# A graph, mixer and expert layer on one core: the first twelve node tiles through all eight experts, the rest routed in six parts

**Trace summary.** How to read it: one execution, slowest core, us unless ns; L and a number is a source line. 1 busy time by engine, 2 the same in 40 slices (tenths; PEclk the granted TensorE clock), 3 DMA queues, 4 the chain that set the end, 5 groups by cost and what they waited for, 6 DMA issues and landing times. The chain is left out here.

```text
span 5082.6 us, 65499 instructions
## 1 busy us (share of the span) xinstructions
PE 3664.3 (72%) x20724; PEld 3186.0 (63%) x20724; DVE 1835.7 (36%) x5362; ACT 1476.5 (29%) x3684; POOL 3705.7 (73%) x3855
## 2 busy tenths in 40 slices
PE   6977776666666666665777664588768877787896
PEld 5866765555555555554556542487658767677786
DVE  7723224444444444442444321123112312222444
ACT  4711112222222222221222100144324333343332
POOL 2277777777777777776777777777777777777786
PEclk8988886666666666665666555599769978888998
DMA  4533332233223323323233223466546646666987
GB/s 145 161 102 109 107 98 84 86 88 88 86 86 91 87 86 90 88 85 107 79 89 92 79 76 93 119 191 187 173 123 197 189 144 184 182 180 189 240 219 186
DMA packets 494615, 646.32 MB, mean 127 GB/s; under 512 B 130888, under 2 KB 403559, under 8 KB 493895
## 3 DMA queue, kind: packets, MB, share of 16 engines
q1 hardware_dynamic: 336580, 372.13, 24.5%
q0 software_dynamic: 157696, 269.98, 19.4%
HBM read 474.54 MB, written 166.74 MB: 126 GB/s over the span
## 5 line engine op out<-in xcount | busy, mean ns | idle before, releaser
L650 POOL DMA_INDIRECT gathered_rows<-g_table,idx x3328 | 3164.8, 951 | 1019.8 <-issue 1012.3
L669 PE MATMUL bank<-onehot,gathered_rows 128*128 128x80 f32 x6656 | 1554.1, 344 | 1197.1 <-DMA gathered_rows<-g_table,idx 1174.1
L669 PEld LDWEIGHTS bank<-onehot,gathered_rows 128*128 128x128 f32 x6656 | 1264.0, 244 | 1536.9 <-DMA gathered_rows<-g_table,idx 1017.4
L713 DVE TENSOR_TENSOR aggT<-aggT,bank 128x80 f32 x416 | 98.9, 238 | 1170.3 <-PE bank L669 1159.8
L1779 PE MATMUL bank<-nodes,aggT 128*125 x1984 | 499.5, 396 | 13.2 <-ACT aggT L1832 8.3
L1779 PEld LDWEIGHTS bank<-nodes,aggT 128*125 128x125 f32 x1984 | 370.2, 197 | 65.2 <-issue 17.7
L1832 ACT ACTIVATE aggT<-bank,work 128x125 f32<-128x125 f32 x992 | 280.0, 368 | 366.7 <-PE bank L1794 291.8
L1794 PE MATMUL bank<-work,aggT 128*128 128x125 f32 x1984 | 287.9, 306 | 41.4 <-ACT aggT L1832 36.6
L1794 PE MATMUL bank<-work,nodes 128*128 128x125 f32 x1984 | 283.5, 303 | 37.2 <-ACT aggT L1832 36.9
L690 DVE TENSOR_TENSOR onehot<-bank,dstT 128x1280 f32<-128x1280 f32 x208 | 308.3, 1482 | 0.2 <-issue 0.2
L1945 POOL DMA_INDIRECT onehot<-expert_out_rows,slots x200 | 253.9, 1269 | 74.6 <-issue 56.2
(11 more groups left out here) (185 smaller groups left out, 4666.0 us busy)
## 6 DMA issues: line engine op xcount, KB each, us to landing
gathered_rows<-g_table,idx POOLq DMA_INDIRECT x3328, 2.5
aggT<-in_ffn_W SPq DMA_DIRECT2D x100, 512.0 KB
nodes<-in_ffn_W SPq DMA_DIRECT2D x91, 512.0 KB
expert_in_rows<-zeros SPq DMA_DIRECT2D x124, 250.0 KB
work<-expert_in_rows SPq DMA_DIRECT2D x124, 224.0 KB
expert_out_rows<-aggT SPq DMA_DIRECT2D x124, 224.0 KB
xnT_tiles<-gathered_rows SPq DMA_DIRECT2D x50, 250.0 KB, 2.8
more<-xnT_tiles SPq DMA_DIRECT2D x100, 125.0 KB, 2.2
```

The costliest lines, as they stand in the source:

```text
L650: nc.gpsimd.indirect_dma_start(self.rows[:, k, :], None, table, bass.IndirectOffsetOnAxis(ap=idx[par][:, e:e + 1], axis=0)).then_inc(got[k ...
L669: mm = nc.tensor.matmul(window[w][:, 0:SPAN], self.rows[:, k, :], onehot[par][:, e, :], start=(e % WIN == 0), stop=(e % WIN == WIN - 1))
```

**Old kernel.**

- median of three: 5090.26 us (5086.98 to 5096.22)
- the profiled execution, its own time: 5084.4 us
- its span: 5082.6 us
- TensorE busy: 3664.3 us (72%)
- VectorE busy: 1835.7 us (36%)
- ScalarE busy: 1476.5 us (29%)
- GpSimd busy: 3705.7 us (73%)
- mean granted TensorE clock: 0.753 of full

**Reference program.**

```python
edge_index = jnp.stack([src, dst])
xn = _layernorm(x)
x = x + gnn(xn, edge_index) + mix(xn)      # two GCN layers (256-128-256); linear attention, MLP, two layernorms
xf = _layernorm(x)                         # the expert layer
_, idx = jax.lax.top_k(xf @ Wg + bg, 2)
mf = jax.nn.one_hot(idx, 8).sum(axis=-2)
h = gelu(einsum('td,edh->teh', xf, W1) + b1[None])     # D 256, E 8, H 512
y = einsum('teh,ehd->ted', h, W2) + b2[None]
x = x + einsum('ted,te->td', y, mf)
```

**Change tried.** The first twelve node tiles are no longer routed. Their turned, normalised rows are kept in a table; from step 27 on a new rider, Dense, runs each pair of them through all eight experts, one expert a stage, a stage every 11 slots, 48 stages, and adds each expert's output, times the node's 0 or 1 for it, to x2 in place; then it stores the pair as output. The other 88 tiles are routed in parts of 22, 20, 18, 14, 8 and 6; a part of T tiles has 2T + 7 slot tiles, 218 in all. Slot tiles start at step 62 and follow each other after 4 slots up to step 108, then after 5. The last part's rows for the scatter have buffers of their own.

```diff
-ROUTED_AT = [31, 53, 73, 87, 99, 107]
-SCATTERED_AT = [34, 56, 76, 90, 102]
-EXPERTS_AT = [42, 64, 83, 99, 111, 122]
+DENSE, DENSE_AT, DENSE_SLOTS = 12, 27, 11
+ROUTED_AT = [41, 61, 79, 93, 101, 107]
+SCATTERED_AT = [44, 64, 82, 96, 103]
+EXPERTS_AT = [62, 75, 88, 101, 108, 114]
...
-PART_TILES = [24, 22, 20, 14, 12, 8]
+PART_TILES = [22, 20, 18, 14, 8, 6]
...
+        if e == 15 and live(tn, 0, DENSE):
+            sp.wait_ge(s["xmT"], tn + 1)
+            sp.dma_start(k.d_xmT[tn:tn + 1, :, :].rearrange("a p f -> (a p) f"),
+                         self.xmT.rearrange("p k n -> p (k n)")).then_inc(self.xmT_saved, 16)
...
+class Dense(Rider):
...
+        self.at = {DENSE_AT * k.EPT + g * DENSE_SLOTS: g for g in range(self.stages)}
...
+    def pe(self, pe, n, par, r, e):
+        k, s, mm = self.k, self.s, self.k.nc.tensor.matmul
+        g, pair, x = self.due(n, e, 7)
+        if g is not None:
+            pe.wait_ge(s["hT"], (g + 1) * k.HC)
+            if g > 0:
+                pe.wait_ge(s["added"], 4 * g)
+            for b in range(2):
+                for c in range(k.HC):
+                    last = mm(self.ybank[0:P, b * k.C:(b + 1) * k.C],
+                              self.hT[g % 2][:, (2 * c + b) * P:(2 * c + b + 1) * P],
+                              k.W2e[:, (x * k.HC + c) * k.C:(x * k.HC + c + 1) * k.C], start=(c == 0),
+                              stop=(c == k.HC - 1))
+            last.then_inc(s["y"], 1)
+        g, pair, x = self.due(n, e, 0)
+        if g is not None:
...
+            pe.wait_ge(self.W1_in[g % 2], g // 2 * 16 + 16)
...
+            for half in range(2):
+                for c in range(2 * half, 2 * half + 2):
+                    for a in range(2):
+                        last = mm(self.hbanks[half][:, c % 2 * 2 * P:(c % 2 + 1) * 2 * P],
+                                  self.W1[g % 2][:, a * k.H + c * 128:a * k.H + (c + 1) * 128],
+                                  self.xT[pair % 2][:, :, a, :], start=(a == 0), stop=(a == 1))
+                last.then_inc(s["h"], 1)
...
+        self.late = [rows(take) for _ in range(k.parts[-1][1] // 2)]
...
+            for i in range(k.slot_tiles[part] - 1):
...
-                at += 5
-                if at % k.EPT == 15 and at < STREAMED_TO * k.EPT:
-                    at += 1
+                at += 4 if at < STREAMED_TO * k.EPT else 5
```

More of the change, by code:

```diff
@@ L198, in allocate @@
         self.d_xnT = self.dram("xnT_tiles", [NT, 128, 2 * P])
+        self.d_xmT = self.dram("xmT_tiles", [DENSE, 128, 2 * P])
         self.d_xmix = self.dram("xmix_rows", [self.N, C])
@@ L207, in allocate @@
         self.slot_pairs = [sum(self.slot_tiles[:p]) // 2 for p in range(len(PART_TILES))]
-        assert sum(PART_TILES) == NT and all(tiles % 2 == 0 for tiles in PART_TILES)
+        assert DENSE + sum(PART_TILES) == NT and all(tiles % 2 == 0 for tiles in PART_TILES)
         self.eid = self.sb("tile_expert", [1, sum(self.slot_tiles) // 2 * 4], I32)
         self.d_xs = [self.dram(f"expert_in_rows{k}", [n * P, C]) for k, n in enumerate(self.slot_tiles)]
-        self.d_ys = [self.dram(f"expert_out_rows{k}", [n * P, C]) for k, n in enumerate(self.slot_tiles)]
+        self.d_ys = [self.dram(f"expert_out_rows{k}", [(n - 1) * P, C]) for k, n in enumerate(self.slot_tiles)]
         self.phase_sems = []
@@ L1321, in __init__ @@
             "brought", "gnn", "x2", "stats", "var", "ln", "rstd", "xm", "xm_turned", "xmT", "score", "scored")}
+        self.xmT_saved = k.sem("gate_xmT_saved")
         self.x_in, self.x2_st, self.xm_st = ([k.sem(f"gate_{n}{b}") for b in range(2)]
@@ L1411, in act @@
                 act.wait_ge(s["score"], tn)
+            if 0 < tn <= DENSE:
+                act.wait_ge(self.xmT_saved, 16 * tn)
             nc.scalar.activation(self.xmT, self.turn[:, 0:2 * P].rearrange("p (k n) -> p k n", k=2),
@@ L1466, in __init__ @@
         self.grids = take(4 * most * NE)[0:P]
+        self.marks = k.work[0:P, 1500:1500 + DENSE * NE]
+        self.marked = k.sem("route_marked")
+        assert DENSE <= most
         assert most_slots * NE <= 4 * most * NE and NE <= most
@@ L1492, in dve @@
     def dve(self, dve, n, par, r, e):
+        if (n, e) == (DENSE_AT - 1, 3):
+            self.choose_first(dve, None)
+        if (n, e) == (DENSE_AT - 1, 10):
+            self.choose_second(dve, None)
+            mark = self.views(None)[3][3]
+            self.k.nc.vector.tensor_copy(self.marks.rearrange("p (n e) -> p n e", e=self.k.NE), mark).then_inc(self.marked, 1)
         for part, at in enumerate(ROUTED_AT):
@@ L1509, in views @@
         k = self.k
-        first_tile, NT = k.parts[part]
+        first_tile, NT = (0, DENSE) if part is None else k.parts[part]
         nodes = slice(first_tile, first_tile + NT)
@@ L1605, in dve_end, with __init__, due, wait_done @@
         dve.wait_ge(self.routed, self.parts)
+class Dense(Rider):
+    def __init__(self, k, gate, routes, mixer, out):
+        self.k, self.gate, self.routes, self.mixer, self.out = k, gate, routes, mixer, out
+        self.s = {n: k.sem("dense_" + n) for n in ("h", "hT", "y", "added")}
+        self.W1_in, self.xT_in, self.x2_in, self.stored = ([k.sem(f"dense_{n}{b}") for b in range(2)] for n in (
+            "W1_in", "xT_in", "x2_in", "stored"))
+        W = 2 * P
+        columns = lambda flat: flat.rearrange("p (b a n) -> p b a n", b=2, a=2)
+        self.xT = [columns(k.work[:, 1000:1000 + 2 * W]), columns(k.work[:, 3700:3700 + 2 * W])]
+        self.hT = [k.work[:, at:at + k.HC * W] for at in (0, 2700)]
+        self.acc = [hot[:, :, :].rearrange("p a b -> p (a b)")[0:P, k.EPT * SPAN:k.EPT * SPAN + 2 * k.C].rearrange(
+            "p (b c) -> p b c", c=k.C) for hot in k.onehot]
+        take = k.carve(k.nodes1[:, k.nodes1_left:])
+        self.W1 = [take(2 * k.H) for _ in range(2)]
+        self.ybank, self.hbanks = k.bank[3], k.bank[5:7]
+        self.pairs = DENSE // 2
+        self.stages = self.pairs * k.NE
+        self.at = {DENSE_AT * k.EPT + g * DENSE_SLOTS: g for g in range(self.stages)}
+        assert DENSE_AT > mixer.at + mixer.tiles + 1
+        assert max(self.at) + 14 < EXPERTS_AT[0] * k.EPT - 14
+    def due(self, n, e, after):
+        g = self.at.get(n * self.k.EPT + e - after)
+        return (None, None, None) if g is None else (g, g // self.k.NE, g % self.k.NE)
+    def wait_done(self, eng):
+        eng.wait_ge(self.s["added"], 4 * self.stages)
+    def sp(self, sp, n, par, r, e):
+        k, s = self.k, self.s
+        g, pair, x = self.due(n, e, -12)
+        if g is not None:
+            if g == 0:
+                self.mixer.wait_done(sp)
+            if g > 1:
+                sp.wait_ge(s["h"], 2 * (g - 1))
+            sp.dma_start(self.W1[g % 2].rearrange("p (a k h) -> p a k h", a=1, k=2),
+                         k.t["ffn_W1"][:, x:x + 1, :, :]).then_inc(self.W1_in[g % 2], 16)
+            if x == 0:
+                if pair > 1:
+                    sp.wait_ge(s["h"], 2 * (pair - 1) * k.NE)
+                sp.wait_ge(self.gate.xmT_saved, 32 * (pair + 1))
+                sp.dma_start(self.xT[pair % 2].rearrange("p b a n -> p b (a n)"),
+                             k.d_xmT[2 * pair:2 * pair + 2, :, :].rearrange("a p f -> p a f")).then_inc(
+                                 self.xT_in[pair % 2], 16)
+        g, pair, x = self.due(n, e, -4)
+        if g is not None and x == 0:
+            if pair > 1:
+                sp.wait_ge(self.stored[pair % 2], pair // 2 * 32)
+            for h in range(2):
+                sp.wait_ge(self.gate.x2_st[h], pair * 32 + 32)
+            move_rows(sp, self.acc[pair % 2], k.pair_rows(k.d_x2, 2 * pair), self.x2_in[pair % 2])
+        g, pair, x = self.due(n, e, 13)
+        if g is not None and x == k.NE - 1:
+            sp.wait_ge(s["added"], 4 * (g + 1))
+            move_rows(sp, k.pair_rows(self.out, 2 * pair), self.acc[pair % 2], self.stored[pair % 2])
+    def wait_stored(self, eng):
+        for b in range(2):
+            eng.wait_ge(self.stored[b], 32 * len(range(b, self.pairs, 2)))
+    def sp_end(self, sp):
+        self.wait_stored(sp)
+    def pe(self, pe, n, par, r, e):
[5 more added lines that the diff above has]
+                pe.wait_ge(s["added"], 4 * g)
+            for b in range(2):
+                for c in range(k.HC):
[5 more added lines that the diff above has]
+        g, pair, x = self.due(n, e, 0)
+        if g is not None:
+            if g == 0:
+                pe.wait_ge(self.experts.loaded, 64)
+            if x == 0:
+                pe.wait_ge(self.xT_in[pair % 2], pair // 2 * 16 + 16)
+            pe.wait_ge(self.W1_in[g % 2], g // 2 * 16 + 16)
+            if g > 0:
+                pe.wait_ge(s["hT"], g * k.HC)
+            for half in range(2):
[5 more added lines that the diff above has]
+                last.then_inc(s["h"], 1)
+    def act(self, act, n, par, r, e, final):
+        k, s = self.k, self.s
+        g, pair, x = self.due(n, e, 1)
+        if g is not None:
```

(129 more changed lines are left out.)

10 lines of the change are left out of this document (5 added, 5 removed).

**Estimate beforehand.** GpSimd sets the pace in the second aggregation; behind the last gather TensorE and GpSimd are nearly level. 5090 - 80 + 35 gives about 5045 us; predicted 5043 us, with 4998 to 5090 holding it 8 times in 10.

**Outcome.** New time over old: 0.9879, so faster.

The changed kernel took 5030.01 us (median of three, 5018.21 to 5033.42) where the kernel before took 5090.26 us. The ratio is 0.9879, 95% interval 0.9865 to 0.9894, so 60 us or 1.2% faster. It is the slowest of the three, so its trace shows a little less than the median gain.

The account below looks back on a forecast made before the run.

Parts of the forecast that it names:

- The saving behind the last gather: Drain after the last gather: twelve fewer slot tiles and one pair fewer to combine (31 us left) save 50 us.
- The saving in the gathering steps: Steps of 16 gathers in the second aggregation: twenty scatters fewer on GpSimd, worth 30 us.
- TensorE's load: Some 24 gathering steps without scatters: a fourth slot tile adds about 4 us, stretching 20 us to 21.5 to 22; 35 us back.
- The dense stages: Beside gathers with no or few slot tiles: 48 stages of some 8 us, TensorE at 18 us a step, just inside 20.

**Why the prediction was right in size, and where it missed.**

**The main cause.** The change is 60 us faster because the row of work on GpSimd, which sets both the gathering steps (104 steps of 16 row gathers) and the end, lost 48 indirect DMAs of 1.5 us (72 us), and because TensorE's work behind the last gather shrank enough to let the second half of them count; 12.7 us of the 72 went into a new wait for the routing. Leaving only those 48 DMAs out of the kernel before brought 40 us (ratio 0.9922): the 24 scatters in the gathering steps came through as 37 us, and the 24 combine gathers behind them only lengthened GpSimd's last wait to 48.3 us. The other half needs fewer slot tiles (batches of 125 rows in the expert layer) behind step 104, 65 instead of 77: in the changed kernel GpSimd no longer waits over 2.7 us for a slot tile's output, while with 92 of them and the same DMAs those waits came to 94 us and the kernel took 5115.1 us.

**The saving behind the last gather.** The forecast was 50 us, between the 58 us of TensorE's slot tiles and the 42 us of GpSimd's own work. The traces show 47 us. The size held, but it was GpSimd's row that set it. From the last gather to the last slot tile's closing addition TensorE's side fell by 63 us (355.6 to 293.0 us) and ended 51 us ahead of the end, where the step had put 31 us. GpSimd's 28 indirect DMAs fewer are worth the 42 us, combine gathers of 1253 instead of 1269 ns another 3 us, and its waits of over 1 us in this stage came to 25 us in both kernels: the 12.6 us for the last part's expert rows gave way to 12.7 us for VectorE's sums, which stand behind slot tiles in VectorE's program order.

**The saving in the gathering steps.** The forecast was 30 us for twenty scatters less. The traces show 3.9 us. The 30 us are there, but 26 us went elsewhere: 12.7 us in one wait of GpSimd for the routing of the fifth part (a part is a group of node tiles that are routed together), 4.5 us in two waits for rows to scatter, 4.2 us by a later start of the first step, and 5 us by gathers of 952 instead of 947 ns. The cause of the last two, 9 us, is not shown. Both stand in the two traces that have the dense stages and four slot tiles a step together, and in none of the other four. The late start lies ahead of everything that the change does.

The 12.7 us belong to the change. Routing of that part starts at step 101 and its last instruction stands in slot 8 of step 103, and the scatter now stands in slot 7 of step 103. Before, three steps lay between, not two. The same wait came to 8.7 us without the dense stages and to 11.5 us with three slot tiles a step. Scattering one step later took it away, though waits for rows to scatter grew by as much. The prediction did not look at this distance.

**TensorE's load, the step that failed.** The forecast took 35 us back, since a fourth slot tile a step should stretch some 24 steps from 20 us to 21.5 or 22 us. That did not happen. From step 64 to step 96, with 1.5 us for each scatter taken off, the gathers took 640.4 us before, 643.0 us after, and 640.0 us with the changed kernel at three slot tiles a step. So four a step cost 3 us there, no more than the two waits for rows to scatter that lie in those steps. The reason is in TensorE's rows. The fourth tile was charged at 4 us a step on top of the 17.4 us that three a step took (173.9 of 200 us, at clock 0.92). From 3900 to 4100 us the changed kernel was busy 174.4 us with three a step (1175 matmuls, clock 0.93) and 194.6 us with four (1412 matmuls, clock 1.00). The fourth tile thus added 2 us a step, half of the charge, as the matmuls got cheaper with it: those of one kind in the slot tiles took 277 ns each instead of 310 ns. TensorE is then 97% busy and still under GpSimd's pace.

For the gathering steps the forecast was 5 us longer on balance (30 off, 35 back), and the traces show 3.9 us shorter. That the two are so close is luck: a loss by TensorE that wasn't there stood against 26 us of losses that nobody had counted. So the forecast of 5043 us (its terms add up to 5045) came out 13 us from the measured 5030 us.

The Trainium skill, "TensorE: Matmul & The Clock Gate", Part 1, says that the clock gate has two states, 1.2 and 2.4 GHz, chosen by how busy TensorE has lately been. The traces agree: a mean granted clock of 0.50 is the lower level throughout, 1.00 the upper, and 0.92 a mix. The failed step's 4 us match 26 matmuls of 0.150 us, the average of the stretch at clock 0.92, and leave out what a higher clock gives to all the other matmuls.

**The dense stages.** The forecast was that 48 stages of about 8 us, in which the first twelve node tiles go through all experts, fit beside the gathers, with TensorE at 18 us a step. They did: without them the kernel's ratio was 0.9881 (5032.1 us), with them 0.9879, no difference beyond the intervals. TensorE was busy 170 of 200 us where they start, 17 us a step. They added only 41 us there, as the clock stood at 0.90 instead of 0.50, and over 600 us the gather matmuls took 297 ns each instead of 453 ns.

**Four slot tiles a step.** The prediction charged it as a cost in the gathering steps, and its use stood there only as the 65 slot tiles left behind them. The gain depends on it: with three a step from the same late start, 92 slot tiles lay behind step 104, GpSimd waited 94 us for them, and the kernel took 5115.1 us, slower than before.

**Why GpSimd's count matters so much.** The Trainium skill, "DMA: Bandwidth & Descriptors", section on SWDGE, HWDGE and iDMA, has the descriptors of every DMA issued from GpSimd, indirect ones too, computed in software on that engine. The trace agrees in kind: GpSimd is occupied 0.95 us by a gather of 128 rows and 1.19 us by a scatter of 125 rows. The gather's time is the same where TensorE is 87% busy (945 ns) and where it is 97% busy (946 ns).

What stays open: the 4.5 us of waits for rows to scatter go with four slot tiles a step. In steps 64 to 96 two such waits came to 4.5, 7.9 and 9.3 us in the three traces with four a step, and none was over 1 us in the three with three a step. Whether fuller DMA queues do it (the share rose from 0.64 to 0.76 in the densest stretches) or the place of the loads in program order wasn't tried. The split of the remaining 20 us among fewer slot tiles a part, the closer spacing and the new buffers of the last part wasn't tried either.

**What to carry to other kernels.**

When two engines are level in the last stage, taking work from one turns into a wait for the other: leaving out the GpSimd half alone gave 40 of 72 us. Look at how far the last item of each engine is from the end, before and after, and at the waits that reach one engine by way of a third: here 8.0 us came to GpSimd through VectorE's program order. Work put on a TensorE that stands at a low granted clock and does not set the pace can be nearly free, and work on a nearly full one should be priced from a stretch at the full clock. When a schedule is moved, list the distance in steps from each producer to its consumer: one distance cut from three steps to two showed as a wait of 12.7 us here.

**What the runs showed of the hardware.**

More matmuls made the others faster. From 2900 to 3100 us the granted clock was 0.50 with 400 matmuls and 129 us busy, and 0.90 with 849 matmuls and 170 us busy.

A fourth slot tile a step did the same on a smaller scale: 237 more matmuls in 200 us added 20 us of busy time, with the granted clock at 1.00 instead of 0.93.

A GpSimd gather of the second aggregation took 952 ns in the two traces that have dense stages and four slot tiles a step together, and 945 to 948 ns in the other four. From step 27 to step 60, where the dense stages run, it took 949 to 953 ns in the three traces with them and 943 to 945 ns in the three without. The first step of the second aggregation started at 2352 or 2353 us in the former two traces and at 2349 or 2350 us in the other four, though the change does nothing ahead of it. Of the changed kernel three executions lay 15 us apart, so differences of a few us between single traces are weak evidence.
